# Four transformer layers on one core: mask products behind the scores of a head, rows in runs per partition, and the order of GpSimd's fills

### Which function is being tuned?

```python
Q, K, V = heads(xn @ Wq + bq), heads(xn @ Wk + bk), heads(xn @ Wv + bv)   # 16 heads of 8
scores = einsum("bhnd,bhmd->bhnm", Q, K) / sqrt(8)
scores = scores + mask        # layer 1: -inf above the diagonal; layer 3: also a decay, -0.25 * log(i - j)
s = merge(einsum("bhnm,bhmd->bhnd", softmax(scores), V)) @ Wo + bo
top_v, top_i = top_k(xn @ router, 2);  w = softmax(top_v)
y = sum over the 2 chosen e of  w_e * (act(xn @ W1[e] + b1[e]) @ W2[e] + b2[e])   # layer 1: silu, no biases; layer 3: gelu
x = x + s * silu(y)
```

### Which lines change?

In `max_scores` all score products of a head come first and then all of its mask products; in `scores` the same, for mask (layer 1) and decay products (layer 3). The start flag is set only on the first piece of a bank. The tiles of sorted rows are loaded with 2 adjacent rows per partition, the block rows with 4 adjacent rows per partition, and the table of destination rows follows the second. GpSimd takes the layernorm's reciprocal roots ahead of its fills; the first fill waits for them.

```diff
-                               .rearrange("(h p) c -> p h c", p=P)).then_inc(xs_in[u].sem, 16)
+                               .rearrange("(p h) c -> p h c", p=P)).then_inc(xs_in[u].sem, 16)
...
-            halves = y_rows[0:Y_ROWS, :].rearrange("(w k i p) c -> w k p i c", w=2, k=B, p=P)
+            halves = y_rows[0:Y_ROWS, :].rearrange("(w k p i) c -> w k p i c", w=2, k=B, p=P)
...
         def _(pool):
+            HALF = TOKENS // 2
+            for n in range(2):
+                c = slice(n * HALF, (n + 1) * HALF)
+                pool.wait_ge(mv, (n + 1) * HALF)
+                pool.tensor_scalar(var_eps[:, c], mean_var[:, c, 1], LN_EPS, 1.0, ALU.add,
+                                   ALU.mult).then_inc(var, 1)
+                pool.wait_ge(var, n + 1)
+                pool.tensor_tensor(rstd[:, c], var_eps[:, c], g["minus_half"][:, 0:HALF],
+                                   ALU.pow).then_inc(rs, 1)
...
                 if n:
                     pool.wait_ge(setup, n)
+                else:
+                    pool.wait_ge(rs, 2)
                 pool.memset(tile, value).then_inc(setup, 1)
-            HALF = TOKENS // 2
-            for n in range(2):
...
+                outs = []
                 for part, pieces in enumerate(MAX_PARTS):
                     out = turn(k - ahead, parts, "max", ahead, h, part)
+                    outs.append(out)
                     for i, lo, n in pieces:
                         n = max(n, 256)
                         pe.matmul(out[:, lo:lo + n], qm[0:96, h % QM, i * P:(i + 1) * P],
-                                  k4[0:96, gr, 0:n], start=True, stop=False)
+                                  k4[0:96, gr, 0:n], start=lo == 0, stop=False,
+                                  skip_group_check=True)
+                for out, pieces in zip(outs, MAX_PARTS):
+                    for i, lo, n in pieces:
                         last = pe.matmul(out[:, lo + i * P:lo + (i + 1) * P], g["ident_bf"][:, :],
-                                         g["causal_q"][:, :], start=False, stop=True)
+                                         g["causal_q"][:, :], start=False, stop=True,
+                                         skip_group_check=True)
                     last.then_inc(s["max_ps"].sem, 1)
...
-                for c, blocks in enumerate([(0,), (1,), (3, 2)]):
-
-                    pe.wait_ge(s["probs"].sem, s["probs"].now(b, 3 * (h - 1) + c + 1))
...
+                blocks = [(0, 0, 0, T), (1, 1, 0, T - P), (2, 3, 0, 256), (2, 2, 256, 256)]
+                for c, kb, lo, n in blocks:
+                    if kb != 2:
+
+                        pe.wait_ge(s["probs"].sem, s["probs"].now(b, 3 * (h - 1) + c + 1))
+                    pe.matmul(bank[c][:, lo:lo + n], k4[:, gr, kb * P:(kb + 1) * P],
+                              qm[:, h % QM, T - n:T], start=lo == 0, stop=False,
+                              skip_group_check=True)
+                for c, kb, lo, n in blocks:
+                    if power_law:
...
+                        pe.matmul(bank[c][:, lo:lo + n], g["ident_r"][:, :],
+                                  g["decay_hi"][:, at:at + n], start=False, stop=False,
...
+                        last = pe.matmul(bank[c][:, lo:lo + n], g["ident_r"][:, :],
+                                         g["decay_lo"][:, at:at + n], start=False, stop=True,
...
+                    else:
+                        at = lo + (P if kb == 3 else 0)
+                        last = pe.matmul(bank[c][:, at:at + P], g["ident_bf"][:, :],
+                                         g["causal_k"][:, :], start=False, stop=True,
+                                         skip_group_check=True)
+                    if kb != 3:
+                        last.then_inc(s["s_ps"].sem, 1)
...
-                                   + [np.arange(TOKENS)[None, :] * P + p[:, None]],
+                                   + [np.arange(TOKENS)[None, :] // NB * T + np.arange(TOKENS)[None, :] % NB
+                                      + NB * p[:, None]],
```

More of the change, by code:

```diff
@@ new lines, in scores @@
+                blocks = [(0, 0, 0, T), (1, 1, 0, T - P), (2, 3, 0, 256), (2, 2, 256, 256)]
[7 more added lines that the diff above has]
+                    if power_law:
+                        at = 0 if kb == 3 else P
+                        pe.matmul(bank[c][:, lo:lo + n], g["ident_r"][:, :],
[3 more added lines that the diff above has]
+                                         g["decay_lo"][:, at:at + n], start=False, stop=True,
+                                         skip_group_check=True)
+                    else:
+                        at = lo + (P if kb == 3 else 0)
+                        last = pe.matmul(bank[c][:, at:at + P], g["ident_bf"][:, :],
+                                         g["causal_k"][:, :], start=False, stop=True,
+                                         skip_group_check=True)
+                    if kb != 3:
+                        last.then_inc(s["s_ps"].sem, 1)
```

### What does the profiler show before the change?

The page is one execution under the profiler, slowest core; times in us unless marked ns, Lnnn a source line. Parts: engine busy times, 40 slices in busy tenths (PEclk is TensorE's granted clock), DMA queues, the critical chain, the costliest instruction groups (busy, mean ns, idle before and its releaser), DMA issues. The chain is left out here.

```text
span 2767.6 us, 48693 instructions
## 1 busy us (share of the span) xinstructions
PE 2336.5 (84%) x13550; PEld 1908.5 (69%) x13551; DVE 2088.9 (75%) x3911; ACT 1474.2 (53%) x2771; POOL 1129.2 (41%) x1117
## 2 busy tenths in 40 slices
PE   3888888885899999998973777757999999998993
PEld 2555555554677777777972565646888888888993
DVE  5777777775899999995445677776888888886443
ACT  2333333332677778776542323323777777776662
POOL 3222222223455555553543333342444454543443
PEclk9899999996899999999996888867999999999996
DMA  6100000001100000001221000010000000000223
GB/s 245 53 0 0 0 0 0 0 0 43 38 10 9 9 8 7 9 9 41 76 82 45 0 0 0 0 51 33 10 8 9 6 9 6 9 7 17 67 71 109
DMA packets 66056, 75.76 MB, mean 27 GB/s; under 512 B 8950, under 2 KB 59638, under 8 KB 65014
## 3 DMA queue, kind: packets, MB, share of 16 engines
q1 hardware_dynamic: 52540, 52.84, 5.9%
q0 software_dynamic: 9216, 19.94, 2.2%
q10 hardware_dynamic: 4224, 2.10, 0.3%
HBM read 52.83 MB, written 35.00 MB: 32 GB/s over the span
## 5 line engine op out<-in xcount | busy, mean ns | idle before, releaser
L833 DVE TENSOR_REDUCE neg_max<-psum 128x1 f32<-128x512 f32 (+3 forms) x1024 | 430.2, 480 | 80.5 <-PE psum L1046 77.4
L848 DVE TENSOR_TENSOR p_lo<-probs,p_hi 128x896 fp32r<-128x896 f32 (+1 forms) x512 | 467.9, 953 | 15.8 <-ACT p_hi L563 13.9
L556 ACT ACTIVATE probs<-psum 128x384 f32<-128x384 f32 (+1 forms) x768 | 362.3, 526 | 143.9 <-PE psum L1074 84.6
L440 POOL TENSOR_SCALAR qm<-q,head_mask 16x512 fp32r<-16x512 f32 x256 | 186.6, 739 | 529.5 <-ACT q L535 331.7
L563 ACT ACTIVATE p_hi<-probs 128x896 fp32r<-128x896 f32 (+1 forms) x512 | 376.8, 791 | 0.8
L1044 PE MATMUL psum<-k,qm 96*128 96x256 f32 (+2 forms) x1024 | 327.8, 402 | 35.9 <-DVE neg_max L833 20.1
L1092 PE MATMUL psum<-p_hi,vs 128*128 128x256 f32 (+2 forms) x1024 | 340.2, 343 | 5.2 <-DVE p_lo L848 4.9
L1067 PE MATMUL psum<-qm,k 128*128 128x256 f32 (+2 forms) x1024 | 327.1, 364 | 0.0
L431 POOL TENSOR_SCALAR qm<-q,head_mask 96x512 fp32r<-96x512 f32 x256 | 277.6, 1087 | 95.9 <-DVE q L793 81.9
L1094 PE MATMUL psum<-p_lo,vs 128*128 128x256 f32 (+2 forms) x1024 | 307.9, 323 | 0.0
L487 POOL DMA_INDIRECT y_rows<-o_t,to_row x160 | 154.8, 968 | 209.5 <-ACT o_t L631 182.3
(11 more groups left out here) (271 smaller groups left out, 5676.0 us busy)
## 6 DMA issues: line engine op xcount, KB each, us to landing
xs<-sorted SPq DMA_DIRECT2D x84, 144.0 KB
probs<-y_rows SPq DMA_DIRECT2D x32, 256.0 KB, 3.1
wup<-l_wup SPq DMA_DIRECT2D x2, 2048.0 KB, 7.9
wdn<-l_wdn SPq DMA_DIRECT2D x2, 2048.0 KB, 7.8
y_rows<-o_t,to_row POOLq DMA_INDIRECT x160, 2.2
stage<-l_wup SPq DMA_DIRECT2D x17, 128.0 KB, 2.2
x_res<-L_attn_x ACTq DMA_DIRECT2D x8, 256.0 KB, 6.7
sorted<-tok,place POOLq DMA_INDIRECT x128
```

Source lines behind the costliest of these rows:

```text
L440: pool.tensor_scalar(qm[96:112, h % QM, :], q4[96:112, gr, :].bitcast(F32), g["head_mask"][96:112, h:h + 1], 1.0, ALU.mult, ALU.mult).then ...
L556: act.activation(probs[:, h % 2, at:at + n], bank[c][:, lo:lo + n], ACT.Exp, scale=float(HD) ** -0.5).then_inc(s["probs"].sem, 1)
L833: dve.tensor_reduce(neg_max[:, i, 96 + h:97 + h], src[:, lo:lo + n], AX.X, ALU.max, negate=True).then_inc(s["neg_max"].sem, 1)
L848: dve.tensor_tensor(p_lo[:, h % 2, lo:end_at], probs[:, h % 2, lo:end_at], p_hi[:, h % 2, lo:end_at].bitcast(F32), ALU.subtract)\
```

### How fast was the old version?

| what | value |
|---|---|
| profiled execution, own time | 2769.34 us |
| its span on the core | 2767.6 us |
| granted TensorE clock, mean | 0.913 |
| TensorE products busy | 2336.5 us (84%) |
| VectorE busy | 2088.9 us (75%) |
| ScalarE busy | 1474.2 us (53%) |
| GpSimd busy | 1129.2 us (41%) |
| VectorE in the 40 slices of 69 us | `5777777775799999995445677776888888886443` |
| TensorE products in these slices | `3888888885899999998973777757999999998993` |
| reductions of maxima (L833), all | 1024 in 430.2 us |
| subtractions for the low part (L848), all | 512 in 467.9 us |
| load of block rows (`probs<-y_rows`), issue to landing | 3.1 us median, 256 KB, 32 of them |

### Faster or slower?

Run time went up by 0.59%.

The changed kernel takes 2785.86 us (median of 6 runs, 2783.42 to 2796.64) against 2771.38 us (median of 6 runs) for the kernel before. The ratio is 1.0059, 95% interval 1.0041 to 1.0076: slower by 14.5 us, where 35 us less had been forecast.

What follows compares the result with a forecast made beforehand. The prediction took TensorE to set the pace in layer 3 and VectorE in layer 1. Its terms, 19 (layer 3) + 3 (layer 1) + 9 (GpSimd) + 4 (rows) = 35 us, gave 2737 us, range 2708 to 2759.

Steps and rivals of the forecast that it cites:

- VectorE binds layer 1: Layer 1: VectorE busy nine tenths or more, its own work (reductions 1.68 us, subtractions 1.83 us a head) leaving no slack.
- a small gain of 3 us: Layer 1 heads, where VectorE binds: grouping the mask products was counted as only 3 us gained.
- strongest way to be slower: Layer 1 maxima 0.4 us late in all 128 heads (+51 us), layer 3 gaining nothing: about 2810 us; chance of slower 0.04.
- 0.26 us saved in each head: Layer 3 TensorE: three of four returns from mask to scores go, 0.09 us each; some 33 us over 128 heads.
- 0.45 us lost at each group's transposes: Layer 3: reductions end later with only 0.2 us to spare before transposes; 32 places lose about 0.45 us each, 14 us.
- net 19 us: Layer 3 heads: some 33 us saved on returns from mask to scores, less 14 us lost before the transposes.
- 4.4 us a layer: Start of each softmax layer: GpSimd takes up the statistics without first doing the fills; 9 us in all.
- the fills end in time behind the logits: GpSimd's fills, moved after the roots, still finish in time behind logits, so the 4.4 us a layer is kept.
- Rows in runs: Final loop: longer runs shorten the 3.1 us landing of block rows, 2 us a layer, 4 in all; sorted rows nothing.

### Why was the prediction wrong?

**The main cause.** The kernel got slower because, with all masks behind all four score products, the mask of a head's first product cannot come before TensorE has got all three turning PSUM banks, and VectorE, which sets the pace of layer 1, waits for that mask while TensorE waits for VectorE to empty the last of these banks. In 370 us of layer 1 VectorE's wait for masks rose from 3.2 to 20.0 us and a batch from 71.57 to 73.22 us, 13.2 us over 128 heads (the added wait is 3.3 us a batch, of which shorter subtractions on VectorE gave back about half); the stretches between the ranks and the second pass of scores grew by 4.4 and 5.4 us. With the grouping in `max_scores` alone the kernel took 2791.91 us, 21 us more than before; with the first product and its mask kept ahead and only the rest grouped it took 2758.19 us, 13.5 us less.

TensorE cannot step around the wait: the masks that VectorE needs are ready to run, but they stand behind the product that waits. The Trainium skill, page "TensorE: Matmul & The Clock Gate", section "Step-by-step: what each phase is for", says that only weight loads are pulled ahead and that "The MATMULs themselves stay in program order". The trace agrees: in a head of layer 1 TensorE idles 0.36 us for the bank of the values, while the masks of the first two products stand behind the waiting product in its program.

**Layer 1: the step that failed.** The prediction said that VectorE binds layer 1 and counted a small gain of 3 us, because TensorE's work was off the path there. Right was who binds. Wrong was to conclude that the order of TensorE's work does not matter: an engine without slack is hurt by every delay of what it is fed with. The prediction named this as its strongest way to be slower, sized it at 51 us (0.4 us in all 128 heads) and gave it 4 in 100. Measured were 13 us, since VectorE has other work in most heads when the mask comes late. It waits in six heads a batch, 0.67 us each, always right after it has itself emptied a bank that these products need: of queries and keys (four heads), of the values, of the attention's output. With five of these heads left in the old order, a batch at a granted clock of 1.00 fell from 73.37 to 71.90 us, 1.47 of the 1.80 us that the grouping costs; two of the five are also heads that transpose. So in the changed kernel it is the bank, and not the mere place behind four products, that makes VectorE wait. What the plain delay costs besides, through TensorE's later transposes (8.0 us of waits in the 370 us, none before), stays open: a run that delayed the first mask by 0.46 us without touching the banks cost layer 1 as much (579.4 us for its heads against 567.7), but brought a wait of its own for the low part of the probabilities.

**The stretch from ranks to scores: not in the sum.** Five heads run there without a second score pass to fill the time, so a late mask finds VectorE with nothing else to do: its wait in the last of them, in layer 1, is 2.47 us where it was 0.73 and 0.29 us. The prediction left this stretch out; it grew by 4.4 and 5.4 us. Not all of that is waiting for masks. The mean granted clock of TensorE in this stretch was 0.50 and 0.54 of full speed in the changed kernel, that is 1.2 GHz nearly throughout, against 0.60 and 0.63 before, and in that last head the masks start 1.62 us after the first of the four products, where 0.65 us is enough at 2.4 GHz. At a like clock the grouping costs some 3.5 us: two kernels with it took 36.5 and 36.6 us at 0.64, the kernel before and one with only the second pass grouped 33.0 us each at 0.63 (one or the other layer of each). The other 1 to 2 us go with the lower clock; whether the grouping brought that about was not tested.

**Layer 3: terms right, one missing.** Forecast were 0.26 us saved in each head and 0.45 us lost at each group's transposes, net 19 us. Saved are 0.20 us a head. Some 0.05 us went to the four masks, which take 0.21 us in a row where each had taken 0.04 us between products. The four heads with transposes are 0.27 to 0.29 us longer than before instead of 0.2 us shorter, which is 0.48 us lost each, as forecast. Missing were two more heads a batch, those behind the queries and keys of the next batch (+0.27 us each): their second and third bank come from q and k, which VectorE has to empty. Six heads lose some 0.28 us, ten win 0.1 to 0.2 us; that leaves some 0.25 us a batch and 1.7 us in the heads of the layer, not 19 us. With the first product and its mask ahead TensorE saves only two of the four returns from mask to score products, but loses nothing: heads 623.4 against 638.0 us.

**GpSimd's fills: half.** For taking the reciprocal roots ahead of the fills 4.4 us a layer were forecast, measured 2.2 us (42.3 to 40.1 us from statistics to ranks). The wait for the roots did get 4.3 us shorter: the normalising instructions start 10.7 us after the statistics began, where it was 15.0 us. But the fills that had run beside the statistics now run beside the normalising instructions, whose 32 took 16.2 instead of 8.3 us; one of them lasted 3.68 us beside a fill of 3.61 us, another 3.71 us beside one of 3.52 us, where the longest had been 0.36 us. The step that failed is that the fills end in time behind the logits: they end in time, but they slow VectorE on the way. The Trainium skill, page "SBUF — State Buffer", section "Who interferes with whom", says that VectorE's `tensor_scalar` can, in modes that use two ports, take a second pair of SBUF ports that it shares with GpSimd, and that whoever comes first holds it for the whole instruction. The trace agrees in this, that a normalising instruction was held as long as one fill; which mode it ran in, and who came first, the trace does not show. With five fills put back ahead of the roots, where GpSimd only waits, the stretch took 38.2 us and the whole gain of 4.0 us a layer was there.

**Rows in runs.** Forecast were 4 us, and the final loops got 0.8 and 1.0 us shorter; with the layouts alone the whole did not move (ratio 0.9999). The landing of a block of rows went from 3.1 to 2.9 us only, with 35% fewer packets in all: the term was mis-sized.

**The second pass.** Nothing was counted for it and nothing came: with it alone grouped the kernel took 2770.63 us, ratio 0.9998.

### What carries over to other kernels?

Before reordering an engine that has slack, look at what the engine without slack gets from it first, and at every buffer that must be free before that first piece can come; grouping across buffers of a small ring ties the first result to the slowest of them. Saved switches between kinds of products can be had without that, by leaving the first piece alone and grouping behind it: here that turned 21 us lost into 13.5 us gained. Fills and other filler work of GpSimd belong into its own waits, not beside VectorE instructions that it can hold up.

### What did the runs show of the hardware that had not been expected?

- A fill on GpSimd can hold a VectorE instruction of 0.34 us for 3.7 us, as long as the fill; under the same fills in the kernel before, the statistics instructions kept 274 to 295 ns. GpSimd's second root (3.02 us) ran beside the normalising instructions in the kernel before and held none of them beyond 0.36 us.
- A return from a bf16 mask product to fp32r products costs TensorE 0.06 to 0.09 us: 0.26 us instead of 0.17 us after a 384-column product in the timeline, and 7.3 us in layer 3 for one return less in each of 128 heads. Four mask products in a row take 0.21 us (2168.71 to 2168.92).
- 35% fewer packets for the same bytes left the landing of a 256 KB load within 0.2 us.
- Where TensorE waited more, its granted clock fell in places: with all three banks waited for ahead of each head, batches of layer 1 at a mean granted clock of 1.00, 0.98 and 0.96 took 74.9, 76.4 and 78.0 us. In the kernel before all batches of layer 1 but the last had 1.00.
